# A ring of two turns in place of three for the gathered source rows of an edge-softmax sum

**Profiler page.** How to read it: one execution, slowest core, us unless ns; L and a number is a source line. 1 busy time by engine, 2 the same in 40 slices (tenths; PEclk the granted TensorE clock), 3 DMA queues, 4 the chain that set the end, 5 groups by cost and what they waited for, 6 DMA issues and landing times. The chain is left out here.

```text
span 5749.8 us, 94930 instructions
## 1 busy us (share of the span) xinstructions
PE 3853.1 (67%) x15238; PEld 2333.2 (41%) x15241; DVE 3492.6 (61%) x11989; ACT 1687.0 (29%) x5296; POOL 2704.6 (47%) x2292
## 2 busy tenths in 40 slices
PE   0886676666799999660865887576666674219990
PEld 0332333322477777550643444343333333116660
DVE  3665555556799999761445333677777777204443
ACT  0223333323232323110002231366666662001110
POOL 1116888865488888313021000677777771330006
PEclk9987777767799999865558999668888876559995
DMA  5336777755477777705223111344444440341114
GB/s 138 124 133 113 115 113 116 111 87 81 80 106 105 104 103 105 201 19 190 86 88 120 43 37 51 108 118 118 118 118 118 119 116 8 139 143 63 62 59 138
DMA packets 448370, 591.33 MB, mean 103 GB/s; under 512 B 68436, under 2 KB 376491, under 8 KB 447268
## 3 DMA queue, kind: packets, MB, share of 16 engines
q0 software_dynamic: 184000, 280.60, 28.2%
q1 hardware_dynamic: 236952, 285.24, 16.1%
q10 hardware_dynamic: 27360, 24.92, 1.2%
HBM read 328.75 MB, written 262.60 MB: 103 GB/s over the span
## 5 line engine op out<-in xcount | busy, mean ns | idle before, releaser
L648 POOL DMA_INDIRECT agg<-rows,idx x880 | 1440.8, 1637 | 481.3 <-ACT rows L626 215.5
L2516 POOL DMA_INDIRECT ring<-projected,ix x880 | 862.5, 980 | 848.2 <-ACT ix L2702 580.2
L2801 PE MATMUL pa<-weighted,one_hot 128*128 128x264 f32 x1760 | 719.7, 529 | 291.4 <-DVE weighted L2642 276.2
L661 PE MATMUL pr<-XN,mt 128*128 x1760 | 735.4, 515 | 24.6 <-ACT mt L632 0.8
L2801 PEld LDWEIGHTS pa<-weighted,one_hot 128*128 128x128 f32 x1760 | 357.2, 240 | 556.9 <-issue 261.0
L1884 POOL DMA_INDIRECT y_in<-expert_out,expert_row x150 | 143.8, 959 | 853.5 <-PEq L1877 805.0
L626 ACT ACTIVATE rows<-pr 128x260 f32<-128x260 f32 x880 | 340.6, 387 | 584.9 <-POOLq L647 330.8
L632 ACT ACTIVATE mt<-pm 128x128 f32<-128x128 f32 x880 | 241.2, 274 | 603.0 <-PE pm L670 590.9
L2642 DVE TENSOR_TENSOR weighted<-ring,step_weight 128x264 f32<-128x264 f32 x880 | 365.2, 420 | 86.4 <-issue 78.3
L2651 DVE TENSOR_TENSOR XN<-pa,XN 128x264 f32 x880 | 376.6, 428 | 54.9 <-DVE XN L2651 29.7
L1050 PE MATMUL py<-z,WS 128*128 128x256 f32 x1700 | 401.9, 381 | 2.9 <-DVE z L955 2.9
(11 more groups left out here) (359 smaller groups left out, 6439.0 us busy)
## 6 DMA issues: line engine op xcount, KB each, us to landing
src_rows<-srows SPq DMA_DIRECT2D x110, 512.0 KB, 5.1
agg_in<-agg SPq DMA_DIRECT2D x40, 650.0 KB, 7.0
xi<-expert_in SPq DMA_DIRECT2D x190, 128.0 KB, 2.0
expert_out<-yo ACTq DMA_DIRECT2D x190, 128.0 KB, 1.7
expert_in<-zeros SPq DMA_DIRECT2D x47, 512.0 KB, 5.2
agg<-zeros SPq DMA_DIRECT2D x75, 260.0 KB, 2.3
agg<-rows,idx POOLq DMA_INDIRECT x880
ring<-projected,ix POOLq DMA_INDIRECT x880, 2.8
```

The source lines that it names most:

```text
L648: pool.indirect_dma_start(out=self.g.agg[a][:, :], out_offset=bass.IndirectOffsetOnAxis(ap=self.IDX[:, h, j:j + 1], axis=0), in_=self.R[:, ...
L661: pe.matmul(self.pr[:, j % 2, 0:GW], self.MT[:, j % 4, :], cut(self.g.XN, at * GW, [1, GW]), start=True, stop=True).then_inc(self.s_r, 1)
L2516: pool.indirect_dma_start(out=RG[:, b, j, :], out_offset=None, in_=flat(g.xp, 0, [XW, NP], [1, XW]), in_offset=bass.IndirectOffsetOnAxis(a ...
L2801: pe.matmul(pa[:, j % 4, 0:AW], OH[:, j % 4, :], PR[:, j % 4, :], start=True, stop=True).then_inc(s_pa, 1)
```

**Starting point.**

| what | value |
|---|---|
| time, median of three executions | 5752.38 us |
| the profiled execution: its time, its span | 5751.55 us, 5749.8 us |
| ring gathers on GpSimd, first and last start | 3621.9 to 4751.4 us |
| matmuls of the weighted rows, first and last start | 3652.1 to 4785.4 us |
| window 4252 to 4452 us, busy: POOL, DVE, PE, ACT | 152.44, 153.50, 133.22, 122.55 us |
| TensorE clock granted, 3652 to 3852 us; 4252 to 4452 us | 0.67; 0.83 |
| wait of ScalarE's scores for the gathers, whole phase | 236.5 us in 55 waits |

**Task.**

```python
def _L1_gnn_ref(x, edge_index, W, a_src, a_dst):
    x_proj = (x @ W).reshape(n, H, D)              # H = 8 heads, D = 32
    alpha_src = jnp.einsum('nhd,hd->nh', x_proj, a_src)
    ...
    row, col = (edge_index[0], edge_index[1])
    e = alpha_src[row] + alpha_dst[col]
    m = jax.ops.segment_max(e, col, num_segments=n)
    ...
    e_exp = jnp.exp(e - m[col])
    s = jax.ops.segment_sum(e_exp, col, num_segments=n)
    att = e_exp / (s[col] + 1e-16)
    out = jax.ops.segment_sum(att[:, :, None] * x_proj[row], col, num_segments=n)
    return out.reshape(n, H * D)
```

**Patch.** The ring, and with it the index, penalty, weight and state buffers, has two turns in place of three; the unrolled loops of turns have 27 rounds of two in place of 18 of three. ScalarE copies the indices for the turn one ring length ahead before its first one-hot instead of after its fourth. Every part of the chain for turn i+1 stands three steps later in turn i, in all four engines' programs (the last, ScalarE's weights, after the last step; it stood after step 14).

```diff
--- before.py
+++ after.py
@@ -2415,7 +2415,7 @@
 
 QUARTERS = 4
 QB = U // QUARTERS
-RINGS = 3
+RINGS = 2
 ROUNDS = (TURNS - 1) // RINGS
 assert ROUNDS * RINGS == TURNS - 1 and ROUNDS >= 2
 
@@ -2665,18 +2665,18 @@
                             add(i, j - 2, packs)
                         if n is None:
                             continue
-                        if j == 2:
+                        if j == 5:
                             runs(i + 1, nb, n)
-                        if j == 4:
+                        if j == 7:
                             ends(i + 1)
-                        if j == 6:
+                        if j == 9:
                             chain(i + 1, nb)
-                        if j == 7:
+                        if j == 10:
                             rescaled(i + 1)
-                        if j == 9:
+                        if j == 12:
                             carried(i + 1)
                             argument(i + 1, nb)
-                        if j == 10:
+                        if j == 13:
                             diagonal(i + 1)
                     for j in (U - 2, U - 1):
                         add(i, j, packs)
@@ -2733,24 +2733,23 @@
 
                 def turn(i, b, n, more):
                     nb = (b + 1) % RINGS
+                    if more:
+                        for x in range(QUARTERS):
+                            act.wait_ge(s_g[b][x], n * (16 * QB))
+                        act.wait_ge(s_ix, i + RINGS)
+                        act.activation(IX[:, b, :], cut(g.srci, (i + RINGS) * U, [1, U]), ACT.Copy).then_inc(s_ix, 1)
                     for j in range(U):
                         one_hot(i, j)
-                        if j == 2 and more is not None:
+                        if j == 5 and more is not None:
                             scores(i + 1, nb, n if b < RINGS - 1 else n + 1)
-                        if j == 3 and more:
-
-                            for x in range(QUARTERS):
-                                act.wait_ge(s_g[b][x], n * (16 * QB))
-                            act.wait_ge(s_ix, i + RINGS)
-                            act.activation(IX[:, b, :], cut(g.srci, (i + RINGS) * U, [1, U]), ACT.Copy).then_inc(s_ix, 1)
                         if more is None:
                             continue
-                        if j == 9:
+                        if j == 12:
                             factor(i + 1)
-                        if j == 11:
+                        if j == 14:
                             exponential(i + 1)
-                        if j == 14:
-                            weights(i + 1, nb)
+                    if more is not None:
+                        weights(i + 1, nb)
 
                 scores(0, 0, 1)
                 factor(0)
@@ -2802,13 +2801,13 @@
                                   stop=True).then_inc(s_pa, 1)
                         if not more:
                             continue
-                        if j == 1:
+                        if j == 4:
                             scores(i + 1)
-                        if j == 5:
+                        if j == 8:
                             to_heads(i + 1)
-                        if j == 7:
+                        if j == 10:
                             from_heads(i + 1)
-                        if j == 12:
+                        if j == 15:
                             to_edges(i + 1)
                             factors(i + 1)
```

**Estimate beforehand.** GpSimd's gathers were taken to set the pace, with none taken away. 5752.4 us plus 5 for stops at the ring of two, minus 2 for an earlier end, gave 5755 us, range 5745 to 5782.

**Effect.** Slower: a run takes 0.72% more time than it did.

The changed kernel takes 5795.6 us, the median of four executions (5791.1 to 5798.5), against 5753.0 for the kernel before beside it: a ratio of 1.0072, 95% interval 1.0055 to 1.009, some 42 us slower. The profiled execution's span went from 5749.8 to 5794.1 us.

A forecast was written before the change was run, and what follows sets the result against it.

The forecast's parts named there:

- what the later chain brings: Chain three steps later: three more 0.71 us steps precede the scores wait, so the next turn starts 2.1 us earlier against the gathers.
- step 3: In VectorE's weighing of a turn: two weighings, two steps and a rescale end it some 2.6 us after the turn's start.
- The later weights: At the start of the next turn: they don't hold it, as 1.29 us of window loads stand there anyway.
- The tail from the last gather's start to the last matmul's: At the end of the phase: the last turns end 2 us earlier against the last gather.
- the way to a loss that the prediction named: Packed tail gives 1 us back, the turn isn't brought forward, the gate closes 0.5 us late in 55 turns: 5780 us.
- the gate of the ring of two: Before GpSimd's first quarter: step 3 ends at 20.3 us, GpSimd arrives at 20.9, so it opens about 0.5 us ahead.
- The allowance of 5 us: GpSimd stops for some tenths where TensorE's clock is 0.67 or VectorE is a microsecond late: 5 us for all.
- The longer gathers: GpSimd's gathers: 1.285 us each from start to start, 20.56 us a turn, with no lengthening in the sum.

**Why the prediction was wrong.**

It said 5755 us, 5745 to 5782, most likely no change; measured were 5795.6 us.

Right was that GpSimd's gathers set the pace of this phase (1.285 us from start to start, 0.30 us of it the same gap every time), that nothing in the change could shorten that, and that the question was whether a ring of two makes GpSimd stop. Right also was what the later chain brings, the next turn's weighing forward by 2.1 us: over 45 turns, the next turn's first weighing came 17.9 us after the end of its turn's last gather in place of 20.2, 2.3 us earlier where 2.1 were foreseen, and step 3 ended 2.5 us after the start where 2.6 were foreseen. The later weights did not hold the next turn: with the ring of three put back alone, and the chain left in its later place, the kernel took 5759.6 us against 5757.7 before. The tail from the last gather's start to the last matmul's shortened from 34.0 to 32.3 us, and 2 us were foreseen. So the way to a loss that the prediction named, a turn that does not come forward and a gate 0.5 us late each time, did not happen for that reason: the turn came forward, and GpSimd still stopped for 0.36 us a turn.

The step that failed is the gate of the ring of two: the prediction said that it "opens about 0.5 us ahead in a usual turn", since step 3, the fourth weighing of the turn that holds the slots, would end 20.3 us after that turn's last gather and GpSimd would ask for it at 20.9. It failed in two ways.

First, the sum took a gather to start as soon as step 3 ends. It starts 0.82 us later: that is the distance wherever the gate had been closed. With it the first gather of a turn can start at 17.9 + 2.5 + 0.8 = 21.2 us, while GpSimd arrives at 20.9. The gate is closed by about 0.3 us on average instead of open by 0.5; 8.5 us in all stand there, in 23 of 53 turns.

Second, it looked at the first quarter only. Each turn has four gates, and the second, before the fifth gather, needs step 7, which stands behind VectorE's wait for the scores of the next turn, and these need all gathers of that turn landed. So GpSimd's fifth gather waits for its own sixteenth of the turn before. Step 7 ended on average 5.0 us after those gathers, the restart makes 5.8, and GpSimd arrives after a gap and four gathers, 0.3 + 4 x 1.285 = 5.4 us. That is closed by 0.4 us, however far forward the turn itself starts; 11.5 us stand there, in 41 of 53 turns. The two do not add up, as a stop at one lets the other open: only 9 turns had both. An estimate from the 0.4 us of the second gate alone, over 55 turns, is some 20 us, which is what the two together cost. Among other things the scores wait for the landing, 2.0 us from a last gather's end to their start in the trace of the ring of two with the chain at its old steps. The Trainium skill, DMA: Bandwidth & Descriptors, section "Anatomy of one DMA — SWDGE (gpsimd) path", gives "~2.0 µs" as the fixed setup and completion part of such a DMA, and the trace is near it, not equal: from a gather's start to its landing it has 2.8 us (median), the moving of the rows among them.

The main cause of the 42 us, then, is that with two turns in the ring GpSimd, the engine that sets the pace, waits at the gates of a quarter's four slots: 26.2 us of new gaps between the gathers, 20.0 of them at the first and second gate, and with them 14.3 us of longer gathers. It was shown from both sides. With three turns, all else as changed, the loss is gone (ratio 1.0002). With two turns and a gate for every two slots in place of four it is gone too (5762.0 us, ratio 1.0003), gaps, longer gathers and all. With two turns and the chain at its old steps, where step 3 as well stands behind the scores, the same loop costs some 5 us a turn, and the kernel took 6041 us in its one execution.

Of the new gaps, 5.9 us stand before the second and tenth gather of some turns, where there is no gate. They come at every 88th gather, the 114th, 202nd and so on to the 818th, nine times and 0.33 to 1.53 us long. At the same gathers stand 7.4 us with the chain at its old steps and 7.0 with the second gate alone made finer, but 0.5 with all gates finer and nothing in the kernel before and with three turns. So they go with the stops, at a spacing that counts gathers and not turns; what makes them was not found.

The allowance of 5 us "for some tenths" in turns that are late was mis-sized for that reason: it was meant for the exceptional turn, and the usual one pays 20.0 / 55 = 0.36 us at the gates alone.

The longer gathers the prediction put at nothing: it took 1.285 us from start to start as fixed. How long a gather takes goes by how long after the start of a weighing it starts, and by the same measure before and after: 1.17 us on average at 0.05 to 0.10 us, 1.12 at 0.10 to 0.15, 1.02 at 0.20 to 0.25, and the usual 0.95 at 0.30 to 0.55. What changed is how many start early in a weighing, within 0.30 us of its start: 186 before, 249 after, and what these take above 0.953 us each grew by 15 us, the whole of it. The stops bring many of them there: the 64 gathers that had been stopped at a first or second gate started 0.13 us after a weighing's start (median) and took 1.11 us on average, 10 of the 14.3 us. With the chain at its old steps the 53 stopped gathers started 0.56 us after one instead, and they took 0.95 us (other gathers of that kernel fell early in a weighing, and its sum is 872.0 us). The Trainium skill, SBUF — State Buffer, section "SBUF: two separate sides", says that a VectorE operation with two inputs in SBUF holds the port pair that it shares with GpSimd against a GpSimd operation that reads SBUF. A weighing has both inputs in SBUF, and the trace agrees in that gathers beside a weighing can be longer, but most are not (188 of the 585 that overlap one took 1.05 us or more), so that overlap alone does not block a gather here. That this port is the reason was only argued.

The granted clock (0.83 before, 0.73 after, of 2.4 GHz, a mixture of its two levels) was a follower and not the first cause: in the same window it is 0.81 with the later chain and three turns, 0.83 with two turns and gates by pairs, and 0.73 with the second quarter's gate mended alone, where GpSimd still stops. The slower matmuls are not seen to add to the stops: GpSimd stopped 0.35 us a turn at the two gates in the nine turns of the changed kernel where the clock stood at 1.2 GHz through the first eight weighings, and 0.39 us in the other 44.

**What to carry to other kernels.**

When a ring gets shorter, list every gate of the engine that fills it, not only the first, and ask of each whether what opens it stands behind a wait for that same engine's last work; such a loop has a length of its own, which no slack elsewhere pays for. Put the measured restart of a stopped engine into the sum, here 0.82 us, as it can be larger than the slack. And before memory is spent on a deeper ring, try finer gates: two slots to a gate made two turns as good as three.

**What the runs showed of the hardware that was not expected.**

GpSimd starts an indirect gather 0.82 us after the end of the VectorE operation that it was waiting for, between 0.80 and 0.83 us in all 64 first and fifth gathers that had been stopped; when the gate is open, the gap between two gathers is 0.30 us whether or not a wait stands between them, and eight waits to a turn in place of four cost nothing that could be measured. The trace files most of the time of these stops under "issue", and the whole of the idle time under that name is no measure of the waiting. The same gather took 0.95 us in most cases and up to 1.17 us on average when it started 0.05 to 0.10 us after a weighing. Where the gates of four slots stop GpSimd, a further stop of up to 1.7 us comes at every 88th gather, nine times in the changed kernel. VectorE's first_one_hot operation, 8x128 numbers, took over 0.45 us in place of 0.27 in 6 of 55 turns before and in 30 of 55 after; it goes with the later chain and not with the loss, as it was 24 with three turns and the later chain, at no cost in time, and none with two turns and the old steps.
